# Whole token rows scattered into expert pages, and an expert sum done on TensorE

## The chip, the cores and the metric

The kernel runs on one core of one Trainium2 chip. The metric is device time in microseconds, the median of three runs. The profile is of one execution of its own, whose span and whose time stand beside each other below.

## The reference

4096 tokens of 256 numbers pass two layers, all in float32. The first is a state space layer: a projection, a short convolution, a scan in chunks of 32 tokens, a gate, an output projection and the residual. Then `x2 = layernorm(attention) + x`, and the second layer works on `xm = layernorm(x2)`:

```python
probs = softmax(xm @ gate_w.T)                      # 64 experts
topk_w, topk_idx = top_k(probs, 6); topk_w = topk_w / sum(topk_w)
routed = sum over the token's 6 experts e of  weight_e * (silu(xm @ w1[e].T) @ w2[e].T)   # 256 -> 176 -> 256
shared = (silu(g) * u) @ shared_down.T              # g, u: 256 -> 352
out = x2 + layernorm(routed + shared)
```

## The kernel before, in words

Each engine has its own instruction stream, written out by hand, and engines wait for each other on semaphores. The program is six blocks, one after the other; between two blocks all engines meet, and a block made with `loop_semaphores` has VectorE add a start value (`LEAD` = 4) to each of its semaphores first and clear them all at the end. Inside a loop, `done(n)` is the count at which step n is over, and `done(n, back)` that of `back` steps earlier.

1. `prepare` loads the constants and works out norms and decays. At its end SP fills a DRAM table `places` with blank entries.
2. `scan` runs the state space layer over 32 tiles of 128 tokens. SP loads one input tile in each round.
3. `route` handles 8 groups of 4 tiles: both layer norms, the router's logits, the six largest, the shared expert, and each token's place in its expert's list. VectorE finds those places (`find_places`), and GpSimd writes the token's number there with 24 indirect DMAs in each group (`scatter_group`, one for each tile and choice, 128 entries of 4 bytes). `xm` goes to DRAM as `xm_rows`, in token order, and a token's six weights stay in SBUF as `weight`. At the end of a group GpSimd waits until its scatters have landed.
4. `tables` counts each expert's tokens in tiles of 128, lists which expert and which piece of its list belongs to each tile, scatters the last group, gathers the lists and turns them.
5. `experts` goes over the tiles of all experts, 228 here, in 57 rounds of `WIDE` = 4. Stages of one round step: GpSimd gathers the 128 token rows of tile n+7 (line 1454) and scatters the results of tile n into `y_rows` (line 1460); TensorE turns tile n+3 (1484), multiplies tile n+2 by w1 (1496), turns the hidden rows of n+1 (1506) and multiplies n by w2 (1514); ScalarE does `tanh(n+2)` (1583), `keep_hT(n+1)` (1588) and `ys(n)` (1600), in that order; VectorE does `keep_xT(n+3)` (1552), copies the indices of tile n+7 (1542), `silu(n+2)` (1557) and copies the scatter targets of tile n (1547). SP loads the weights of an expert when an earlier one's buffer is free. TensorE reads the tile's expert number into a register (line 1426) ahead of each multiplication by w1; such a read is `value_load`.
6. `combine` goes over the 32 tiles again: SP loads the six result rows of each of 128 tokens (768 KB), VectorE sums them with six multiply-adds, each waiting for the last (line 1650), then come the statistics (1656), ScalarE's norm (1694), the sum with `x2` (1675) and the store.

Streams are in order: an instruction that waits holds all behind it on its engine.

Of the kernel before, what the change touches and what calls it, by code (L numbers as in the profile page):

```python
# [5 lines left out]
F32 = mybir.dt.float32  # L6
# [24 lines left out]
REGION = B * T + 128  # L31

BLANK = REGION // 32
assert NE * REGION % (128 * BLANK) == 0
# [41 lines left out]
def prepare(nc, once, c, src, res, kept, x_tiles, places, xm_rows):  # L76
# [12 lines left out]
    names = ("early_loaded late_loaded later_loaded cleared blanked w_dt_scaled a_exp weights_scaled "  # L89
# [3 lines left out]
    with ExitStack() as ctx:  # L93
# [24 lines left out]
        @block.sync  # L118
        def _(sp):
            def load(g):  # L120
                if g >= X:
                    sp.wait_ge(s["normed"], g - X + 1)
                sp.dma_start(xin[:, g % X], group(x_tiles, g)).then_inc(x_loaded[g % X], 16)

            for g in range(X):
                load(g)
            for name in late:
                sp.dma_start(c[name][:], src[name]).then_inc(s["late_loaded"], 16)
            for g in range(X, NG):
# [3 lines left out]
            parts_of_places = places.rearrange("(a p r) o -> a p (r o)", p=128, r=BLANK)  # L133
            sp.wait_ge(s["cleared"], 1)
            sp.wait_ge(s["later_loaded"], 16 * len(later))
            for part in parts_of_places:
                sp.dma_start(part, c["blank"][:]).then_inc(s["blanked"], 16)
            sp.dma_start(xm_rows[B * T:B * T + 128, :], kept["zero"][:]).then_inc(s["blanked"], 16)
            sp.wait_ge(s["late_loaded"], 16 * len(late))
            sp.wait_ge(s["blanked"], 16 * (NE * REGION // (128 * BLANK) + 1))  # L140
# [91 lines left out]
        def _(pool):  # L232
# [9 lines left out]
            nc.gpsimd.memset(kept["zero"][:], 0.0).then_inc(s["cleared"], 1)  # L242
# [132 lines left out]
def scan(nc, c, res, kept, x_tiles):  # L375
# [9 lines left out]
             "y_scaled y_both y_gated y_sq out_done ms_eps rms xl attn x_loaded0 x_loaded1 pool_passed")  # L385
    with loop_semaphores(nc, names) as s, ExitStack() as ctx:
# [484 lines left out]
def route(nc, once, c, tok, x_tiles, xm_rows, places):  # L871

    names = ("x_loaded0 x_loaded1 a_stats a_mean_var a_var a_rstd a_nbias a_norm x2 b_stats b_mean_var b_var b_rstd "
             "b_nbias xm turned xm_turned logits top_max exps inv_sum probs top8 top_idx top_f top_sum top_inv "
             "weights scatters_done sel0 sel1 sel2 sel3 sel4 sel5 pos_done pos_kept slots_f slots xm_stored0 xm_stored1 dve_passed pool_passed "
             "gu0 gu1 gu2 gate_tanh0 gate_tanh1 gate_tanh2 silu0 silu1 silu2 h0 h1 h2 down down_kept before0 run0 run1 run2 run3")
    with loop_semaphores(nc, names) as s, ExitStack() as ctx:
        def sb(name, shape, dt=F32):
            return ctx.enter_context(nc.sbuf_tensor(name, shape, dt))
        xin = sb("p3_x", [128, 2, GT, H])
        an = sb("p3_an", [128, 2, GT, H])  # L890
        xm = sb("p3_xm", [128, 2, GT, H])
        xmT = sb("p3_xmT", [128, 2, KH, GT * TILE])
        st = sb("p3_st", [128, 2, 2, GT, 6])
        mv = sb("p3_mv", [128, 2, 2, GT, 2])
        small = sb("p3_small", [128, 2, 12, GT])
# [3 lines left out]
        idf = sb("p3_idf", [128, 2, GT, 8])  # L899
# [10 lines left out]
        turn, rt, gbank, ubank, cnt = banks[0:2], banks[2], banks[3:5], banks[5:7], banks[7]  # L910
        blocks = [(b, min(128, SI - 128 * b)) for b in range(SB)]

        cleared = once("route_cleared")
        with nc.Block() as block:
            @block.vector
            def _(dve):
                nc.vector.memset(runs[:], 0.0).then_inc(cleared, 1)
                dve.wait_ge(cleared, 1)

        block = ctx.enter_context(nc.Block())  # L920

        def tile_of(a, n):
            return a[:, bass.ds(n, 1), :].rearrange("p a b -> p (a b)")

        def group_of(a, n):
            return a[:, bass.ds(n * GT, GT), :]

        @block.sync
        def _(sp):
            with sp.Fori(0, NG // 2) as it:  # L930
                for q in range(2):
                    n = 2 * it + q
                    sp.wait_ge(s["x2"], done(n, 2))
                    sp.dma_start(xin[:, q], group_of(x_tiles, n)).then_inc(s[f"x_loaded{q}"], 16)
                for q in range(2):
                    n = 2 * it + q
                    sp.wait_ge(s["xm"], done(n))
                    sp.dma_start(xm_rows[bass.ds(n * GT * TILE, GT * TILE), :].rearrange("(t p) h -> p t h", p=128), xm[:, q])\
                        .then_inc(s[f"xm_stored{q}"], 16)
            for q in range(2):  # L940
                sp.wait_ge(s[f"xm_stored{q}"], 16 * (NG // 2) + LEAD)

        @block.vector
        def _(dve):
            def variance(n, q, w, src, a_stats, a_mean_var, a_var):

                for t in range(GT):
                    last = nc.vector.bn_stats(st[:, q, w, t, :], tile_of(src, n * GT + t))
                last.then_inc(s[a_stats], 1)
                wait_alone(dve, s[a_stats], done(n), s["dve_passed"])  # L950
                for t in range(GT):
                    last = nc.vector.bn_aggr(mv[:, q, w, t, :], st[:, q, w, t, :])
                last.then_inc(s[a_mean_var], 1)
                dve.wait_ge(s[a_mean_var], done(n))
                nc.vector.tensor_scalar(small[:, q, 3 * w], mv[:, q, w, :, 1], EPS, None, ALU.add).then_inc(s[a_var], 1)

            def nbias(n, q, w, a_rstd, a_nbias):

                dve.wait_ge(s[a_rstd], done(n))
                nc.vector.scalar_tensor_tensor(small[:, q, 3 * w + 2], mv[:, q, w, :, 0], -1.0, small[:, q, 3 * w + 1],  # L960
                                               ALU.mult, ALU.mult).then_inc(s[a_nbias], 1)

            def add_attention(n, q, it):

                dve.wait_ge(s["a_norm"], done(n))
                dve.wait_ge(s[f"x_loaded{q}"], 16 * it + 16 + LEAD)
                nc.vector.tensor_tensor(group_of(tok["x2"], n), an[:, q], xin[:, q], ALU.add).then_inc(s["x2"], 1)
                wait_alone(dve, s["x2"], done(n), s["dve_passed"])

            def largest_logit(n, q):  # L970
                dve.wait_ge(s["logits"], done(n))
                nc.vector.tensor_reduce(small[:, q, 6], rt[:, 0:GT * NE].rearrange("p (a b) -> p a b", a=GT),
                                        mybir.AxisListType.X, ALU.max, negate=True).then_inc(s["top_max"], 1)

            def hidden(n, q, b):

                rows, r = blocks[b][1], (q * SB + b) % 2
                dve.wait_ge(s[f"gate_tanh{b}"], done(n))
                nc.vector.scalar_tensor_tensor(gt[0:rows, q, b, :], gt[0:rows, q, b, :], 1.0, gbank[r][0:rows, :],
                                               ALU.add, ALU.mult).then_inc(s[f"silu{b}"], 1)  # L980
                dve.wait_ge(s[f"silu{b}"], done(n))
                nc.vector.tensor_tensor(hT[0:rows, q, b, :], gt[0:rows, q, b, :], ubank[r][0:rows, :], ALU.mult)\
                    .then_inc(s[f"h{b}"], 1)

            def choose(n, q):

                dve.wait_ge(s["exps"], done(n))
                nc.vector.reciprocal(small[:, q, 8], small[:, q, 7]).then_inc(s["inv_sum"], 1)
                dve.wait_ge(s["inv_sum"], done(n))
                nc.vector.tensor_tensor(ex[:, q], ex[:, q], small[:, q, 8][:, :, None].to_broadcast([128, GT, NE]),  # L990
                                        ALU.mult).then_inc(s["probs"], 1)
                wait_alone(dve, s["probs"], done(n), s["dve_passed"])
# [3 lines left out]
                wait_alone(dve, s["top8"], done(n), s["dve_passed"])  # L996
# [4 lines left out]
            def normalise(n, q):  # L1001

                dve.wait_ge(s["top_idx"], done(n))
                nc.vector.tensor_copy(idf[:, q], idx[:, q]).then_inc(s["top_f"], 1)
                nc.vector.tensor_reduce(small[:, q, 9], top[:, q, :, 0:TOPK], mybir.AxisListType.X, ALU.add)\
                    .then_inc(s["top_sum"], 1)
                dve.wait_ge(s["top_sum"], done(n))
                nc.vector.reciprocal(small[:, q, 10], small[:, q, 9]).then_inc(s["top_inv"], 1)
                dve.wait_ge(s["top_inv"], done(n))
                nc.vector.tensor_tensor(group_of(tok["weight"], n), top[:, q, :, 0:TOPK],  # L1010
# [811 lines left out]
```

## Time and profile before

| | us |
|---|---|
| median of 3 runs | 1911.52 (1911.19 to 1915.54) |
| profiled execution, its own time | 1910.21 |
| its span, first to last instruction | 1908.4 |

| stage | us from the span's start |
|---|---|
| prepare | 0 to 113 |
| scan | 113 to 796 |
| route | 808 to 1127 |
| tables | 1127 to 1167 |
| experts | 1167 to 1775 |
| combine | 1775 to 1908 |

The gaps between stages are the meetings of the engines. Busy time counts the engines' own work; register instructions and the issue of DMAs by SP and ScalarE aren't in it, but stand in the view of a source line, under the engine's name with a q (ACTq, PEldq, SPq). The granted clock is 1.00 at 2.4 GHz and 0.50 at 1.2 GHz; a value between is a mean over a stretch.

### The profile page before, as it was taken

Reading aid. Unit: us, or ns where it says so; the run is one execution under the profiler, and the core shown is the slowest. Engines: PE = TensorE matmul, PEld = TensorE weight load, DVE = VectorE, ACT = ScalarE, POOL = GpSimd, SP = SyncE. Lnnn points to the kernel's source line nnn. Section 1 sums busy time; section 2 is a strip of 40 time slices with the busy share of each in tenths; the row PEclk is TensorE's granted clock in tenths of the full one; section 3 lists DMA queues with packets and bytes.
Section 4 is the critical chain, followed back from the end, with each engine's and each line's share of the span. In section 5 each row is a group of like instructions: output and inputs, shape, how many; then the busy total and the mean of one; then the engine's idle time right before and its main releaser. Section 6 shows DMA issues by size and latency. Waiting matters only on the chain. (4 is left out here: it accounts for less than half of the span.)

```text
span 1908.4 us, 39607 instructions
## 1 busy us (share of the span) xinstructions
PE 1391.6 (73%) x11292; PEld 1056.7 (55%) x11293; DVE 1149.4 (60%) x3627; ACT 774.7 (41%) x2165; POOL 890.1 (47%) x914
## 2 busy tenths in 40 slices
PE   4669999999999999567466623888888888887000
PEld 4547776776777777344344312666666666666000
DVE  3448988998989889356566631333333333333698
ACT  3546656656655655223122201333333333333011
POOL 5112232232223223006776755777777777777000
PEclk9979999999989989768778855999999999999555
DMA  4100000000000000010110002444444444443674
GB/s 137 56 6 7 8 5 5 8 5 5 8 5 5 9 5 7 6 61 12 34 44 11 12 1 85 140 142 146 137 152 139 139 142 140 149 147 103 218 242 165
DMA packets 68168, 136.13 MB, mean 71 GB/s; under 512 B 19617, under 2 KB 39586, under 8 KB 68130
## 3 DMA queue, kind: packets, MB, share of 16 engines
q1 hardware_dynamic: 36912, 69.60, 11.9%
q0 software_dynamic: 28624, 61.48, 9.9%
q10 hardware_dynamic: 2594, 4.60, 0.6%
q8 instruction: 17, 0.28, 0.1%
q14 instruction: 21, 0.17, 0.0%
HBM read 95.51 MB, written 40.11 MB: 71 GB/s over the span
## 5 line engine op out<-in xcount | busy, mean ns | idle before, releaser
L1496 PE MATMUL p_h<-p_w,p_xT 128*128 x920 | 198.5, 339 | 89.0 <-DVE p_xT L1552 40.1
L1454 POOL DMA_INDIRECT p_xe<-xm_rows,p_idx x235 | 226.3, 963 | 75.0 <-issue 69.8
L1460 POOL DMA_INDIRECT y_rows<-p_y,p_to x228 | 224.7, 986 | 69.8 <-issue 32.0
L699 POOL TENSOR_TENSOR small<-small,c_minus_half 128x1 f32<-128x1 f32 x32 | 17.6, 550 | 498.4 <-DVE small L818 498.4
L1514 PE MATMUL p_y<-p_w,p_hT 88*128 x912 | 234.8, 380 | 0.0
L1557 DVE SCALAR_TENSOR_TENSOR p_h<-p_th,p_h 128x176 f32<-128x176 f32 x230 | 77.7, 338 | 253.4 <-ACT p_th L1583 246.3
L1264 POOL DMA_INDIRECT places<-own,scatter_to x192 | 189.7, 988 | 72.9 <-issue 56.7
L1496 PEld LDWEIGHTS p_h<-p_w,p_xT 128*128 128x128 f32 x920 | 138.5, 191 | 138.2 <-issue 136.3
L1583 ACT ACTIVATE p_th<-p_h 128x176 f32<-128x176 f32 x230 | 72.9, 317 | 316.3 <-PE p_h L1496 315.8
L635 ACT ACTIVATE xbd<-xdt 32x128 f32<-32x128 f32 x512 | 157.0, 307 | 68.2 <-DVE xdt L765 62.6
L1552 DVE COPY p_xT<-p_turn 128x256 f32<-128x256 f32 x231 | 98.1, 425 | 136.1 <-PE p_turn L1484 135.2
L1514 PEld LDWEIGHTS p_y<-p_w,p_hT 88*128 88x128 f32 x912 | 155.2, 190 | 12.2
L719 DVE SCALAR_TENSOR_TENSOR acc<-xw,c_conv_w,acc 128x128 f32<-128x128 f32 x480 | 146.8, 356 | 22.4 <-ACT acc L604 17.8
L693 POOL TENSOR_TENSOR v<-r_dAp,c_until 128x512 f32<-128x512 f32 x128 | 149.1, 1194 | 0.0
L1600 ACT ACTIVATE p_y<-p_y 128x256 f32<-128x256 f32 x228 | 87.4, 383 | 111.0 <-PE p_y L1514 108.6
L495 PE MATMUL ring<-v,c_later 128*128 128x512 f32 x256 | 124.8, 612 | 0.4 <-DVE v L780 0.4
L780 DVE TENSOR_TENSOR v<-ring,cbm 128x512 f32<-128x512 f32 x128 | 85.1, 689 | 26.2 <-ACT ring L626 22.9
L1484 PE MATMUL p_turn<-c_ident,p_xe 128*128 128x128 f32 x462 | 90.5, 278 | 13.5 <-DMA p_xe<-xm_rows,p_idx 13.4
L1200 PE MATMUL p_bank<-c_ident,p_xm 128*128 128x128 f32 x64 | 15.0, 412 | 107.4 <-ACT p_xm L1137 107.4
L1506 PE MATMUL p_ht<-c_ident,p_h 128*88 128x128 f32 x458 | 87.8, 274 | 0.0
L1588 ACT ACTIVATE p_hT<-p_ht 88x256 f32<-88x256 f32 x229 | 86.9, 380 | 0.1
L1484 PEld LDWEIGHTS p_turn<-c_ident,p_xe 128*128 128x128 f32 x462 | 63.6, 143 | 41.1 <-DMA p_xe<-xm_rows,p_idx 20.3
(215 smaller groups left out, 2934.3 us busy)
## 6 DMA issues: line engine op xcount, KB each, us to landing
p_y<-y_rows SPq DMA_DIRECT2D x32, 768.0 KB, 4.5
p_w<-in_w SPq DMA_DIRECT2D x128, 176.0 KB
p_x<-in_x SPq DMA_DIRECT2D x16, 512.0 KB, 4.3
xin<-in_x SPq DMA_DIRECT2D x32, 128.0 KB, 2.1
xm_rows<-p_xm SPq DMA_DIRECT2D x8, 512.0 KB, 3.0
out<-p_res ACTq DMA_DIRECT2D x8, 512.0 KB, 4.9
p_xe<-xm_rows,p_idx POOLq DMA_INDIRECT x235
y_rows<-p_y,p_to POOLq DMA_INDIRECT x228
```

The costliest lines, as they stand in the source:

```text
L495: nc.tensor.matmul(ring[ch % 2][:], c["later"][:], v[:, q, ch].rearrange("p a b -> p (a b)"), start=True, stop=True).then_inc(s[f"d{ch}"], 1)
L635: last = nc.scalar.activation(xbd[CH * h:CH * h + CH, q, ch, :, P * h:P * h + P], src, ACT.Copy)
L693: last = nc.gpsimd.tensor_tensor(v[:, q, ch], dA[:, :, None].to_broadcast([128, HG, CH]), c["until32"][:, None, :].to_broadcast([128, HG, ...
L719: last = nc.vector.scalar_tensor_tensor(acc[:, b], xw[:, q, b, :, k:k + HALF], c["conv_w"][:, b, k:k + 1], acc[:, b], ALU.mult, ALU.add)
L1264: nc.gpsimd.indirect_dma_start(tok["places"], bass.IndirectOffsetOnAxis(ap=tok["scatter_to"][:, q, t, k:k + 1], axis=0), tok["own"][:, q, ...
L1454: pool.indirect_dma_start(xe[:, q], None, xm_rows, bass.IndirectOffsetOnAxis(ap=idx[:, q], axis=0))\
L1460: pool.indirect_dma_start(y_rows, bass.IndirectOffsetOnAxis(ap=to[:, q], axis=0), ys[:, q], None)\
L1484: last = nc.tensor.transpose(ps_x[q % 2][:, k * TILE:(k + 1) * TILE], xe[:, q, k * 128:(k + 1) * 128], c["ident"][:])
L1496: last = nc.tensor.matmul(ps_h[q % 2][:, 0:EI], xT[:, q % 2, k * TILE:(k + 1) * TILE], w1[:, bass.ds(buffer, 1), k * EI:(k + 1) * EI].rear ...
L1506: last = nc.tensor.transpose(ps_t[q % 2][0:EK, k * TILE:(k + 1) * TILE], hh[:, q % 2, k * EK:(k + 1) * EK], c["ident"][:])
L1514: last = nc.tensor.matmul(ps_y[q % 2][:, 0:H], hT[:, q % 2, k * TILE:(k + 1) * TILE], w2[:, bass.ds(buffer, 1), k * H:(k + 1) * H].rearran ...
L1552: nc.vector.tensor_copy(xT[:, q % 2], ps_x[q % 2][:, 0:KH * TILE]).then_inc(s["xT"], 1)
```

## The change

- **Rows instead of numbers.** `route` makes a row of 274 floats for each token: `xm`, its six experts, six result places plus one, and six weights times 0.5. The 24 indirect DMAs of a group (`scatter_rows`) now write whole rows of 1096 bytes to `x_rows`, which is cut into 112 pages of 512 rows. An expert's first page is its own; further ones are handed out as counts grow, in new VectorE work inside `find_places`. `xm_rows` and `places` are gone.
- **Blank rows.** `x_rows` is filled with blanks first, in `scan`: four DMAs of 112 partitions by 4384 bytes in each of the 32 rounds, issued by SP. The blanks' source is set by GpSimd in `prepare`, where the fill of `places` is gone.
- **Route written out.** The loop over groups is unrolled without `loop_semaphores`, the norms run two and three groups ahead, and GpSimd doesn't wait any more for a group's scatters to land before the next.
- **Tables.** They list a page number and an expert number for each tile; nothing is gathered or turned. The lists go through DRAM to one partition, and for the experts' numbers to all 128.
- **Experts.** GpSimd's gathers are gone. ScalarE reads the page number of tile n+7 into a register and issues a plain load of 128 rows (`load_x`), after VectorE is through with tile n+3. VectorE picks each row's place and weight by comparing its six experts with the tile's (`pick`, two instructions that also sum over the row) and makes the scatter targets from it (`targets`, two instructions with a wait between them). The two index copies are gone. `ys(n)` is scaled by each row's weight.
- **Combine.** TensorE adds the shared row and the six result rows by seven multiplications with the identity into PSUM, four groups deep; VectorE keeps the statistics and the last sum.

```diff
+PAGE = GT * TILE
+PAGES = NE + B * T * TOPK // PAGE
...
+                    for j in range(4):
+                        sp.dma_start(blank_rows[bass.ds(4 * n + j, 1)].rearrange("a p r -> (a p) r"),
+                                     kept["fill"][0:112].rearrange("p a b -> p (a b)")).then_inc(s["filled"], 16)
+            sp.wait_ge(s["filled"], 16 * 4 * NT + LEAD)
...
+                nc.vector.tensor_tensor(full[:], cnt[:, GT * NE:], limit[:], ALU.is_gt).then_inc(s["full"], 1)
+                nc.vector.tensor_tensor(past[:], rank, each(limit), ALU.is_ge).then_inc(s["past"], 1)
+                dve.wait_ge(s["full"], n + 1)
+                nc.vector.tensor_tensor_scan(prefix[:], one[:], full[:], 0.0, ALU.mult, ALU.add).then_inc(s["prefix"], 1)
+                nc.vector.tensor_tensor(pos[:, q], rank, each(base), ALU.add).then_inc(s["ranked"], 1)
...
+            for n in range(NG):
+                rstd(n + 3, 0, "a_var", "a_rstd")
+                if n:
+                    pool.wait_ge(s["slots"], n)
+                    scatter_rows(nc, tok, n - 1, range(0, 3))
+                rstd(n + 2, 1, "b_var", "b_rstd")
+                if n:
...
+def scatter_rows(nc, tok, n, tiles):
+
+    r = n % 4
...
-            nc.gpsimd.indirect_dma_start(tok["places"], bass.IndirectOffsetOnAxis(ap=tok["scatter_to"][:, q, t, k:k + 1], axis=0),
-                                         tok["own"][:, q, t, k:k + 1], None).then_inc(tok["scattered"][q], 16)
-
-
-def tables(nc, once, c, tok, places, tab_dram):
+            nc.gpsimd.indirect_dma_start(tok["x_rows"], bass.IndirectOffsetOnAxis(ap=tok["scatter_to"][:, r, t, k:k + 1], axis=0),
+                                         tok["row"][:, r, t, :], None).then_inc(tok["scattered"][n], 16)
...
-            def gather(n, q):
-                wait_alone(pool, s["rows"], done(n), s["pool_passed"])
-                pool.indirect_dma_start(xe[:, q], None, xm_rows, bass.IndirectOffsetOnAxis(ap=idx[:, q], axis=0))\
-                    .then_inc(x_loaded[q], 16)
...
-                    gather(WIDE * it + q + WIDE + 3, (q + 3) % WIDE)
...
+            def pick(n, q):
+
+                expert = tok["expert"][:, bass.ds(n, 1)]
+                dve.wait_ge(s["y_kept"], done(n, WIDE))
+                nc.vector.scalar_tensor_tensor(picked[:, q, 0], xe[:, q, H:H + TOPK], expert, xe[:, q, H + TOPK:H + 2 * TOPK],
+                                               ALU.is_equal, ALU.mult, accum_out=target_f[:, q]).then_inc(s["target"], 1)
+                nc.vector.scalar_tensor_tensor(picked[:, q, 1], xe[:, q, H:H + TOPK], expert, xe[:, q, H + 2 * TOPK:ROW],
+                                               ALU.is_equal, ALU.mult, accum_out=weight[:, q]).then_inc(s["weight"], 1)
+
+            def targets(n, q, round_of_q):
+
+                dve.wait_ge(s["target"], done(n))
+                nc.vector.scalar_tensor_tensor(blank[:, q], target_f[:, q], 0.0, c["blank"][:, q:q + 1], ALU.is_equal, ALU.mult)\
+                    .then_inc(s["target_kept"], 1)
+                dve.wait_ge(s["target_kept"], done(n))
+                dve.wait_ge(y_scattered[q], 16 * round_of_q + 16)
+                nc.vector.scalar_tensor_tensor(to[:, q], blank[:, q], -1.0, target_f[:, q], ALU.add, ALU.add)\
+                    .then_inc(s["targets"], 1)
...
                     keep_xT(n + 3, (q + 3) % WIDE)
-                    rows(n + 3 + WIDE, (q + 3) % WIDE)
                     silu(n + 2, (q + 2) % WIDE)
                     targets(n, q, it)
+                    pick(n + 3, (q + 3) % WIDE)
...
+            def load_x(n, q):
+
+                page = act.value_load(tok["page"][0:1, bass.ds(n, 1)], min_val=0, max_val=PAGES * PAGE // 128 - 1)
+                act.dma_start(xe[:, q], pages[bass.ds(page, 1)].rearrange("a p r -> (a p) r")).then_inc(s[f"x_loaded{q}"], 16)
...
                     tanh(n + 2, (q + 2) % WIDE)
                     keep_hT(n + 1, (q + 1) % WIDE)
+                    act.wait_ge(s["weight"], done(n + 3))
+                    act.wait_ge(s["turned"], done(n + 3))
+                    load_x(n + 3 + WIDE, (q + 3) % WIDE)
                     act.wait_ge(s["y"], done(n))
                     act.wait_ge(y_scattered[q], 16 * it + 16)
-                    nc.scalar.activation(ys[:, q], ps_y[q % 2][:, 0:H], ACT.Copy, scale=0.5).then_inc(s["y_kept"], 1)
+                    nc.scalar.activation(ys[:, q], ps_y[q % 2][:, 0:H], ACT.Identity, scale=weight[:, q]).then_inc(s["y_kept"], 1)
...
+        @block.tensor
+        def _(pe):
+            for n in range(NT):
+                g, t = n // GT, n % GT
+                pe.wait_ge(loaded[n % WIDE], 16 * (n // WIDE + 1))
+                if g >= 4 and t == 0:
+                    pe.wait_ge(s["norm"], g - 3)
+                nc.tensor.matmul(total[g % 4][:, t], c["ident"][:], tok["shared"][:, n, :], start=True, stop=False)
+                for k in range(TOPK):
+                    last = nc.tensor.matmul(total[g % 4][:, t], c["ident"][:], yg[:, n % WIDE, k, :], start=False,
+                                            stop=(k == TOPK - 1))
+                last.then_inc(s["summed"], 1)
...
-                    if g and t == 1:
-                        nbias(g - 1)
-                    if g and t == 2:
-                        result(g - 1)
                 stats(g)
+                if g:
+                    nbias(g - 1)
+                    result(g - 1)
```

## Rows read from the trace of the kernel before

**Rows 1.** Busy us by stage: PE, PEld, DVE, ACT, POOL, clock, DMA share, GB/s.
```profile
113.00:796.00 683.00, 639.04 (x7584) 480.52 (x7584) 587.40 (x1216) 411.48 (x1152) 183.53 (x192) 0.96 0.02 6
808.00:1127.00 319.00, 191.28 (x610) 126.38 (x610) 193.58 (x1010) 73.89 (x200) 183.21 (x184) 0.75 0.09 27
1185.00:1762.00 577.00, 488.60 (x2725) 394.69 (x2723) 201.36 (x908) 223.16 (x682) 439.42 (x451) 1.00 0.44 140
1775.00:1908.00 133.00, 0.00 (x0) 0.00 (x0) 115.76 (x280) 16.59 (x32) 9.24 (x8) 0.50 0.66 221
```

**Rows 2.** Timeline of the expert stage, GpSimd: start, length, and idle time before it.
```profile
1402.68 0.96 POOL L1454 DMA_INDIRECT p_xe<-xm_rows,p_idx  x1 [0.30 <-issue]
1403.94 0.98 POOL L1460 DMA_INDIRECT y_rows<-p_y,p_to  x1 [0.30 <-DVE p_to L1547]
```

**Rows 3.** Timeline of the first expert tiles: TensorE, ScalarE, VectorE.
```profile
1185.95 0.32 ACT L1583 ACTIVATE p_th<-p_h 128x176 f32<-128x176 f32 x1 [0.35 <-PE p_h L1496]
1186.30 0.34 DVE L1557 SCALAR_TENSOR_TENSOR p_h<-p_th,p_h 128x176 f32<-128x176 f32 x1 [0.46 <-ACT p_th L1583]
1187.06 0.76 PE L1496 MATMUL p_h<-p_w,p_xT 128*128 x4
1187.87 1.03 PE L1514 MATMUL p_y<-p_w,p_hT 88*128 x4
...
1188.96 0.76 PE L1496 MATMUL p_h<-p_w,p_xT 128*128 x4
```

**Rows 4.** Line 1430, register read of `rounds`: nanoseconds min/median/max, first and last start.
```profile
L1430 ACTq TENSOR_LOAD <-rounds x1: 482/482/482, 1182.5 to 1182.5; - x1
L1430 ACTq FUSED_REGOPS  x1: 180/180/180, 1183.0 to 1183.0; - x1
```

**Rows 5.** Line 1426, TensorE's register read for each tile, 1300 to 1700.
```profile
L1426 PEldq TENSOR_LOAD <-tile x156: 296/308/666, 1301.5 to 1697.3; - x156
```

**Rows 6.** Line 1438, a weight load issued by SP with a computed address.
```profile
L1438 SPq FUSED_REGOPS  x11: 122/123/123, 1306.7 to 1396.5; - x11
...
L1438 SPq DMA_DIRECT2D p_w<-in_w x11: 360/360/361, 1306.9 to 1396.7; - x11
```

**Rows 7.** Timeline of tables, VectorE: two small instructions, the second waiting for the first.
```profile
1132.69 0.15 DVE L1353 CAST p_expert<-p_cell 128x1 int32<-128x1 f32 x1
...
1132.88 0.15 DVE L1354 TENSOR_SCALAR p_expert<-p_expert 128x1 int32<-128x1 int32 x1
```

**Rows 8.** Groups by line, 935:973, VectorE: busy us, mean ns, idle.
```profile
L1049 DVE SCALAR_TENSOR_TENSOR p_junk<-c_expert,p_idf,p_pos 128x64 bf16<-128x64 f32 x24 | 5.1, 281 | 0.0
```

**Rows 9.** Timeline, ScalarE: four plain copies, and four with per-partition bias and scale.
```profile
1108.62 1.21 ACT L1166 ACTIVATE shared<-p_bank 128x256 f32<-128x256 f32 x4 [15.14 <-PE p_bank L1228]
...
1891.44 2.07 ACT L1694 ACTIVATE p_acc<-p_acc,p_small 128x256 f32<-128x256 f32 x4 [13.18 <-DVE p_small L1668]
```

**Rows 10.** Timeline, GpSimd: a group of route begins, the next, and tables begins.
```profile
897.90 1.04 POOL L1100 TENSOR_TENSOR p_small<-p_small,c_minus_half 128x4 f32<-128x4 f32 x1 [4.10 <-DVE p_small L955]
...
935.41 1.04 POOL L1100 TENSOR_TENSOR p_small<-p_small,c_minus_half 128x4 f32<-128x4 f32 x1 [4.42 <-DVE p_small L955]
...
1127.14 0.96 POOL L1264 DMA_INDIRECT places<-own,scatter_to  x1 [13.58 <-SPq L1278]
```

**Rows 11.** Timeline, VectorE: the route stage's first instruction.
```profile
807.91 0.11 DVE L917 MEMSET run<- 128x64 f32 x1 [12.30 <-PEq L63]
```

**Rows 12.** Timeline: head and tail of the expert stage.
```profile
1172.79 0.98 POOL L1454 DMA_INDIRECT p_xe<-xm_rows,p_idx  x1 [0.31 <-issue]
...
1761.65 0.38 ACT L1600 ACTIVATE p_y<-p_y 128x256 f32<-128x256 f32 x1 [0.49 <-PE p_y L1514]
...
1767.23 0.98 POOL L1460 DMA_INDIRECT y_rows<-p_y,p_to  x1 [0.30 <-issue]
```

**Rows 13.** Timeline of the combine stage, VectorE: its first sum, its last statistics.
```profile
1779.67 0.48 DVE L1650 SCALAR_TENSOR_TENSOR p_acc<-p_y,weight,shared 128x256 f32<-128x256 f32 x1 [18.36 <-DMA p_y<-y_rows]
...
1898.57 1.41 DVE L1656 BATCH_NORM_STATS2 p_st<-p_acc 128x6 f32<-128x256 f32 x4
```

More of the change, by code:

```diff
@@ L920, in route, with group, choices @@
         block = ctx.enter_context(nc.Block())
[L922 to L926, printed above, removed]
+        def group(a, n):
+            return a[:, n * GT:(n + 1) * GT, :]
+        def choices(n):
+            return row[:, n % R, :, H:H + TOPK]
         @block.sync
         def _(sp):
[L930 to L941, printed above, removed]
+            for n in range(NG):
+                if n >= 2:
+                    sp.wait_ge(s["x2"], n - 1)
+                sp.dma_start(xin[:, n % 2], group(x_tiles, n)).then_inc(x_loaded[n % 2], 16)
@@ new lines, in _ @@
+            nc.vector.tensor_copy(tok["page_id"][:, 0, :], c["expert"][:]).then_inc(s["cleared"], 1)
+            variance_a(0)
+            variance_a(1)
+            nbias_a(0)
+            variance_a(2)
+            second_input(0)
+            nbias_a(1)
+            nbias_b(0)
+            second_input(1)
+            for n in range(NG):
+                nbias_b(n + 1)
+                nbias_a(n + 2)
+                variance_a(n + 3)
+                largest_logit(n)
+                hidden(n, 0)
+                choose(n)
+                second_input(n + 2)
+                normalise(n)
+                hidden(n, 1)
+                mark(n)
+                hidden(n, 2)
+                find_places(n)
@@ L1302, in _ @@
         def _(pe):
[L1303 to L1306 removed]
+            nc.tensor.matmul(ps[:], c["all"][:], tok["run"][:], start=True, stop=True).then_inc(s["counted"], 1)
         @block.vector
@@ L1371, in _ @@
+            last.then_inc(s["floats_ready"], 1)
+            nc.vector.memset(tok["freed"][:, 0:WB], 0)
+            nc.vector.tensor_copy(tok["freed"][:, WB:NE], end[0:1, 0:NE - WB])
+            then(nc.vector.tensor_scalar(first[0:1, 0, 0:1], end[0:1, NE - 1:NE], 3.0, None, ALU.add))
+            then(nc.vector.tensor_copy(tok["rounds"][:], first[0:1, 0, 0:1]))
+            then(nc.vector.tensor_scalar(tok["rounds"][:], tok["rounds"][:], 2, None, ALU.logical_shift_right))
         @block.gpsimd
@@ L1372, in _ @@
         def _(pool):
[L1374 to L1379 removed]
+            scatter_rows(nc, tok, NG - 1, range(GT))
@@ L1400, in experts @@
+            act.wait_ge(s["ints_stored"], 16)
+            act.dma_start(tok["tile"][:, 0:MAXT], tab_ints[0:1, :]).then_inc(s["ints_loaded"], 16)
+            act.dma_start(tok["page"][:, 0:MAXT], tab_ints[1:2, :]).then_inc(s["ints_loaded"], 16)
+            act.wait_ge(s["ints_loaded"], 32)
+def experts(nc, once, c, tok, dram, x_rows, y_rows):
     WIDE = 4
-    x_loaded = [once(f"expert_x_loaded{q}") for q in range(WIDE)]
+    U32 = mybir.dt.uint32
     y_scattered = [once(f"expert_y_scattered{q}") for q in range(WIDE)]
@@ L1403, in experts @@
     blank_targets = once("expert_blank_targets")
-    names = ("w_loaded rows turned xT h tanh silu h_turned hT y y_kept targets pool_passed")
+    names = ("w_loaded x_loaded0 x_loaded1 x_loaded2 x_loaded3 turned xT h tanh silu h_turned hT y y_kept "
+             "target weight target_kept targets pool_passed act_passed")
     with loop_semaphores(nc, names) as s, ExitStack() as ctx:
@@ L1588, in keep_hT @@
                 nc.scalar.activation(hT[:, q % 2], ps_t[q % 2][0:EK, 0:2 * TILE], ACT.Copy).then_inc(s["hT"], 1)
+            for n in range(WIDE):
+                load_x(n, n)
             tanh(0, 0)
-            tanh(1, 1)
+            for n in range(WIDE - 1):
+                if n == 1:
+                    tanh(1, 1)
+                act.wait_ge(s["weight"], done(n))
+                act.wait_ge(s["turned"], done(n))
+                load_x(n + WIDE, n)
             keep_hT(0, 0)
@@ L1729, in build @@
-            scan(nc, c, res, kept, dram["x"])
-        tok = {"places": places, "scatter_to": sb("scatter_to", [128, 2, GT, TOPK], mybir.dt.uint32),
-               "own": sb("own", [128, 2, GT, TOPK]),
-               "scattered": [once(f"scattered{q}") for q in range(2)],
+            prepare(nc, once, c, src, res, kept, dram["x"])
+            scan(nc, c, res, kept, dram["x"], x_rows)
+        tok = {"x_rows": x_rows, "scatter_to": sb("scatter_to", [128, 4, GT, TOPK], mybir.dt.uint32),
+               "scattered": [once(f"scattered{n}") for n in range(NG)],
@@ L1738, in build @@
+               "page": sb("page", [1, MAXT + 8], mybir.dt.int32), "expert": sb("expert", [128, MAXT + 8]),
+               "page_key": sb("page_key", [128, NG + 1, NE]), "page_id": sb("page_id", [128, NG + 1, NE]),
                "freed": sb("freed", [1, NE], mybir.dt.int32), "rounds": sb("rounds", [1, 1], mybir.dt.int32)}
-        route(nc, once, c, tok, dram["x"], xm_rows, places)
-        tables(nc, once, c, tok, places, tab_dram)
-        experts(nc, once, c, tok, dram, xm_rows, y_rows)
+        with ExitStack() as inner:
+            tok["row"] = inner.enter_context(nc.sbuf_tensor("row", [128, 4, GT, ROW], F32))
+            route(nc, once, c, tok, dram["x"], x_rows)
+            tables(nc, once, c, tok, tab_ints, tab_floats)
```

701 lines of the change are left out of this document (353 added, 348 removed).

## The prediction

> **What bounds the kernel now.** I read the busy time of each stage first. The scan keeps TensorE busy for 639 of 683 us, so it is TensorE's. Route keeps no engine much over 60%. In the expert stage TensorE is busy for 489 of 577 us at a full clock and GpSimd for 439. Combine is VectorE's, 116 of 133 us [rows 1]. GpSimd's share misleads. Its timeline shows that between two indirect DMAs there is a gap of 0.30 us, and that gap is not slack. A tile needs one gather and one scatter, 0.96 + 0.30 + 0.98 + 0.30 = 2.54 us, back to back [rows 2]. The stage's first tiles show what the others can do while seven gathers are still in stock: TensorE starts the multiplication by w1 at 1187.06 and again at 1188.96, so it needs 1.90 us a tile [rows 3]. From the first result on, the 228 tiles take 2.54 us each, and GpSimd's issue of DMAs sets that.
>
> In route GpSimd takes 37.51 us a group (897.90 to 935.41), and 4.1 to 4.4 of them are a wait: it drains its scatters, VectorE then finishes the places and only after that begins the next norm [rows 10]. After the last group it stands for 13.58 us until the table stage begins [rows 10]. In combine VectorE's sums run from 1779.67 to 1898.57 without a break, 119 us [rows 13].
>
> **Experts, the part that decides.** The gathers leave GpSimd, so its share of a tile falls to 0.98 + 0.30 = 1.28 us and it binds no more. TensorE could go at 1.90. But the change closes a new ring through two in-order streams. In one round ScalarE's order is tanh(n+2), keep_hT(n+1), the wait for VectorE's weight of n+3, load_x(n+7), ys(n), and then tanh(n+3). VectorE's order is keep_xT(n+3), silu(n+2), targets(n), pick(n+3). So tanh(n+2) frees silu(n+2); behind silu stand targets(n) and pick(n+3); pick frees load_x(n+7); behind that stands ys(n), and behind ys(n) the next tanh. Nothing can run ahead of this ring, so a tile takes at least its sum:
>
> - tanh's start to silu's start 0.35, silu 0.34 [rows 3].
> - targets: two instructions on one column, the second waiting for the first, 0.19 from start to start, and 0.15 for the second [rows 7].
> - pick: two instructions with a sum over the row. The same form on 64 columns takes 5.1 / 24 = 0.21 each [rows 8]; on six columns it lies between the 0.15 of a one-column instruction and that. With 0.21 VectorE's side is 1.45; with 0.15, and a tenth off for overlapping starts, 1.24. I take 1.40.
> - load_x on ScalarE: the register read took 0.48 there once and its check 0.18 [rows 4]; TensorE's read for each tile has a median of 0.31 [rows 5]; I take 0.40. An address 0.12 and the issue 0.36 [rows 6]. Gaps between them can be nothing, or the 0.30 that GpSimd shows between its DMAs [rows 2]; I take 0.09. Sum 1.15, bounds 0.97 and 1.44.
> - ys(n) to the next tanh: a plain copy of this shape takes 1.21 / 4 = 0.30, one with a bias and a scale for each partition 2.07 / 4 = 0.52 [rows 9]. It gets a scale and no bias: 0.43.
>
> The ring is 1.40 + 1.15 + 0.43 = 2.98 us, with 2.51 and 3.41 as bounds. Against 2.54 that is 0.44 more in 227 rounds: +100 us (-7 to +197). The Trainium skill (DMA: Bandwidth & Descriptors, section "Latency and other measured facts") puts the floor of a tensor_load at about 600 ns. By that the ring would be 3.18 and the whole time some 1995; the rows above, at 0.31 and 0.48, speak against it, and I keep to them.
>
> Head and tail: the first gather is issued at 1172.79, behind four scatters of zeros; ScalarE can load at once, but the first weights still have to come, so -5. At the end the last scatter starts at 1767.23 though its tile was ready by 1761.65, since gathers of blank tiles stand between [rows 12]: -5.
>
> **Route and tables.** GpSimd still issues 24 scatters a group. The rows are 1096 bytes instead of 4, but the scatter of 1024-byte results takes 0.98 [rows 2] against the 0.96 of four bytes [rows 10], so I give the size nothing: 24 x 1.26 + 2 x 1.24 (the norms' powers) = 32.7 us. VectorE has 193.6 / 8 = 24.2 us of work a group [rows 1] and gets some 16 small instructions for the pages, about 5 us [rows 7, 8], and waits of about 4 that stay. I take 34 a group, six periods, 6 x 3.5 = -21. The first places come some 4 later, for the page work and more norms ahead. Most of the 13.58 goes, as no drain and no clearing of semaphores stands there: -10. The gather of lists and the turning after the last scatter go: -5, and the table chain, with its way through DRAM, hides behind the last 24 scatters (30 us). Sum -32; I take -30 (-45 to 0, should VectorE be the limit at 37.5). The 12.30 us ahead of route [rows 11] lose the raising of route's semaphores, not the clearing of the scan's: -5 (-9 to 0).
>
> **Scan.** 128 fills of 0.49 MB are 63 MB in 683 us, 92 GB/s. The DMA engines are busy there for 2%, and carry 140 GB/s in the expert stage at 44% [rows 1]. They hide it, and scan's input loads are issued two rounds ahead on the same queue: 0. Without that cover 0.3 us in each of 32 rounds would be +10.
>
> **Combine.** Per tile 7 multiplications of 256 columns, two passes each: 3584 columns. A tile's twelve passes in the expert stage are 2240 columns in 1.90 us, 0.85 ns a column [rows 3]. So 3.04 us a tile, 97 in all at the full clock, 194 at the half, which is what stands there now with TensorE idle [rows 1]. The transfers, 29.4 MB, need 88 us at 221 / 0.66 = 335 GB/s [rows 1] and stay below. I give the first tiles 4 us at the half clock: 101 against 119, -18. The tail grows by 3, since VectorE's last statistics now stand ahead of the norm and store of the group before. Sum -15 (-25 to +78).
>
> **Sum**, against the profiled execution's 1910.2 (1.3 below the median, so the same for this purpose): -5 - 30 - 5 + 100 - 5 - 15 = +40, **1950 us**.
>
> **Rivals.**
>
> - **The ring is shorter than its rows, and the kernel is faster.** All else gives 60 us, so the point that decides is a ring of 2.54 + 60 / 227 = 2.80, or a load_x of 0.97 instead of 1.15, which is its lower bound. If ScalarE's queue goes through load_x without holding ys(n), TensorE's 1.90 is the limit: 227 x -0.64 = -145, so 1705. A ring of 2.6 gives 1864. For it: the relief of GpSimd is certain, and TensorE has shown its pace [rows 3]. Against it: the read, its check, the address and the issue are four separate instructions in ScalarE's and SP's own queues [rows 4, 6]. 0.21.
> - **Gain and loss cancel**, a ring within 2.77 to 2.83: 0.08.
> - **TensorE's clock falls in the expert stage.** It would be busy for 1.90 of 2.98 us, 64%. In route it is busy for 60% at a mean clock of 0.75, in the expert stage for 85% at 1.00 [rows 1]. At 0.75 a tile takes 2.53 and hides in the ring; at 0.50 it takes 3.8, +286, so 2136; alternating, about 3.3 and 2023. 0.07. The Trainium skill (TensorE: Matmul & The Clock Gate, section "HAM oscillation") says that waits between short bursts put the clock back time after time; the route stage agrees with it, at a clock of 0.75.
> - **Combine's sums stay at the half clock**, 194 us: +93 against -18 on top, 2045. For it: the clock there is 0.50 now. Against it: the passes are dense, and the expert stage is at 1.00. 0.04.
>
> **How the numbers follow.** The forecast, a ring above 2.83, gets 0.60. A difference of 0.3%, some 6 us, is about what a measurement here tells from none. Faster 0.21, same 0.08, slower 0.60 + 0.07 + 0.04 = 0.71. The range leaves out a ring below 2.67 and one above 3.29 or a cold TensorE: 1880 to 2020. The forecast's own range is 1917 to 2020.
>
> **What would show it.** In the expert stage: VectorE's pick ends right before ScalarE's load issue, ys follows that issue, tanh follows ys, and a tile takes about 3.0 us; GpSimd idles for more than half of it; TensorE has one gap of about a microsecond in each tile. ScalarE's load line shows a read of 0.3 to 0.5 and an issue of 0.36. In route: 34 us a group. In combine: TensorE dense at 3.0 to 3.4 us a tile. The prediction is wrong if tanh waits for TensorE instead of following ys, if the tile takes under 2.8, or if the scan's tiles get longer than 21.3 us under the fills.

## The result, and the profile after

The changed kernel takes 1945.5 us (median of four, 1942.86 to 1949.38) against 1913.52 for the kernel before (four, 1911.19 to 1915.54): a ratio of 1.0169 [1.0143, 1.0195], 32 us slower. The profiled execution took 1943.25 us, with a span of 1941.4 against 1908.4. The forecast was 1950.

First the busy times by stage (columns as in [rows 1]), of the kernel after: scan, route, experts, combine.

```profile
112.00:791.00 679.00, 634.14 (x7584) 476.33 (x7584) 588.00 (x1216) 411.18 (x1152) 183.56 (x192) 0.97 0.30 99
797.00:1084.00 287.00, 186.08 (x626) 119.02 (x626) 214.35 (x1140) 72.98 (x200) 180.84 (x184) 0.78 0.28 97
...
1142.00:1816.00 674.00, 547.65 (x2694) 386.42 (x2694) 290.60 (x1799) 217.57 (x672) 215.70 (x225) 1.00 0.41 122
...
1826.00:1941.40 115.40, 98.46 (x448) 86.13 (x448) 26.10 (x88) 15.44 (x32) 8.09 (x8) 0.93 0.73 255
```

In the expert stage GpSimd's share has fallen to a third, and no engine has taken its place: TensorE is busy for 81% of the time, less than the 85% before [rows 1]. That is the sign of a ring, a stage in which everybody waits for somebody. The timeline of one of its tiles (start, length, and idle time before it; ScalarE, VectorE, ScalarE's load issue, and one multiplication of TensorE) shows it:

```profile
1475.70 1.12 PE L1558 MATMUL p_y<-p_w,p_hT 88*128 x4
...
1477.58 0.31 ACT L1640 ACTIVATE p_th<-p_h 128x176 f32<-128x176 f32 x1
...
1477.92 0.34 DVE L1611 SCALAR_TENSOR_TENSOR p_h<-p_th,p_h 128x176 f32<-128x176 f32 x1 [1.59 <-ACT p_th L1640]
1478.18 0.15 DVE L1601 SCALAR_TENSOR_TENSOR p_blank<-p_targetf,c_blank 128x1 f32<-128x1 f32 x1
...
1478.36 0.16 DVE L1605 SCALAR_TENSOR_TENSOR p_to<-p_blank,p_targetf 128x1 uint32<-128x1 f32 x1
...
1478.48 0.22 DVE L1593 SCALAR_TENSOR_TENSOR p_picked<-p_xe,expert 128x6 f32<-128x6 f32 x1
...
1478.78 0.08 DVE L1595 DVE_READ_ACCUMULATOR p_picked<-p_xe,expert 128x1 f32 x1
...
1479.62 0.34 ACTq L1635 DMA_DIRECT2D p_xe<-x_rows  x1
...
1480.07 0.47 ACT L1667 ACTIVATE p_y<-p_y,p_weight 128x256 f32<-128x256 f32 x1 [1.92 <-PE p_y L1558]
...
1480.44 0.31 ACT L1640 ACTIVATE p_th<-p_h 128x176 f32<-128x176 f32 x1
```

From tanh to tanh, 2.86 us, each of these instructions waits for the one before it. The wait of 1.92 that the view gives to TensorE's `y` is not one for TensorE: that multiplication (line 1558) had begun at 1475.70 and taken 1.12. What held the result copy was ScalarE's own stream. Between pick's end at 1478.86 and the issue at 1479.62 there are 0.76 us with no busy engine in them. The view of the lines 1634 and 1635, ScalarE's queue (lengths in nanoseconds: least, median, most), tells what fills them:

```profile
L1634 ACTq FUSED_REGOPS  x266: 37/94/152, 1301.7 to 1698.3; - x133
L1634 ACTq TENSOR_LOAD <-page x133: 273/278/293, 1301.8 to 1698.0; - x133
L1634 ACTq SEQ_ASSERT  x133: 18/18/18, 1302.3 to 1698.5; - x133
...
L1635 ACTq DMA_DIRECT2D p_xe<-x_rows x133: 344/344/384, 1302.5 to 1698.7; - x133
```

The tanh instructions of five tiles on end show that not every tile takes 2.86:

```profile
1501.58 0.31 ACT L1640 ACTIVATE p_th<-p_h 128x176 f32<-128x176 f32 x1
...
1504.43 0.31 ACT L1640 ACTIVATE p_th<-p_h 128x176 f32<-128x176 f32 x1
...
1507.41 0.32 ACT L1640 ACTIVATE p_th<-p_h 128x176 f32<-128x176 f32 x1
...
1510.70 0.31 ACT L1640 ACTIVATE p_th<-p_h 128x176 f32<-128x176 f32 x1
...
1513.57 0.31 ACT L1640 ACTIVATE p_th<-p_h 128x176 f32<-128x176 f32 x1
```

The intervals are 2.85, 2.98, 3.29 and 2.87. The pattern comes back every four tiles: a round takes 0.55 us more than four tiles of 2.86. The period is that of the loop, so the text calls this the round's turn; no run takes it apart. The mean is 3.00 (first tanh 1129.0, last 1816.6, 229 intervals).

The timelines of route (GpSimd) and of its first instruction (VectorE) answer to [rows 10, 11]. The group shown takes 33.06 us, GpSimd waits for no other engine inside it, 8.82 us are left ahead of the last group's scatters, and the meeting ahead of route takes 6.33:

```profile
796.90 0.11 DVE L1108 MEMSET run<- 128x64 f32 x1 [6.33 <-PEq L71]
...
875.26 1.04 POOL L1143 TENSOR_TENSOR p_small<-p_small,c_minus_half 128x4 f32<-128x4 f32 x1
...
908.32 1.04 POOL L1143 TENSOR_TENSOR p_small<-p_small,c_minus_half 128x4 f32<-128x4 f32 x1
...
1084.21 0.96 POOL L1303 DMA_INDIRECT x_rows<-row,scatter_to  x1 [8.82 <-POOLq L884]
```

In the timeline of combine TensorE begins a tile every 3.02 us; here are the first three starts, and VectorE's last statistics:

```profile
1830.79 1.22 PE L1712 MATMUL p_total<-shared,c_ident 128*128 128x256 f32 x2 [14.91 <-DMA p_y<-y_rows]
...
1835.41 0.59 PE L1712 MATMUL p_total<-shared,c_ident 128*128 128x256 f32 x2
...
1838.43 0.59 PE L1712 MATMUL p_total<-shared,c_ident 128*128 128x256 f32 x2
...
1929.28 1.42 DVE L1730 BATCH_NORM_STATS2 p_st<-p_total 128x6 f32<-128x256 f32 x4 [6.76 <-PE p_total L1714]
```

### The profile page after: what moved, and what is told of

Its sections match the earlier page's. It is cut to its first block and busy times, and to the rows that moved or that the text cites. A ratio compares the mean times of both kernels' runs of the same rounds, so it can differ in the third digit from the quotient of the medians.

```text
span 1941.4 us, 42615 instructions
## 1 busy us (share of the span) xinstructions
PE 1543.3 (79%) x11754; PEld 1127.0 (58%) x11755; DVE 1175.2 (61%) x4493; ACT 770.0 (40%) x2166; POOL 653.6 (34%) x680
## 5 line engine op out<-in xcount | busy, mean ns | idle before, releaser
L1508 POOL DMA_INDIRECT y_rows<-p_y,p_to x228 | 218.6, 959 | 476.1 <-ACT p_y L1667 475.5
L1667 ACT ACTIVATE p_y<-p_y,p_weight 128x256 f32<-128x256 f32 x228 | 107.9, 473 | 462.5 <-PE p_y L1558 326.5
L1558 PE MATMUL p_y<-p_w,p_hT 88*128 x912 | 254.5, 402 | 0.3 <-ACT p_hT L1645 0.3
L1303 POOL DMA_INDIRECT x_rows<-row,scatter_to x192 | 187.9, 978 | 66.1 <-issue 57.3
L1550 PE MATMUL p_ht<-c_ident,p_h 128*88 128x128 f32 x458 | 96.4, 292 | 93.6 <-DVE p_h L1611 93.6
L1550 PEld LDWEIGHTS p_ht<-c_ident,p_h 128*88 128x88 f32 x458 | 38.1, 123 | 149.4 <-DVE p_h L1611 149.1
L1714 PE MATMUL p_total<-p_y,c_ident 128*128 128x256 f32 x384 | 89.1, 382 | 0.0
```

Source lines behind the costliest of these rows:

```text
L1303: nc.gpsimd.indirect_dma_start(tok["x_rows"], bass.IndirectOffsetOnAxis(ap=tok["scatter_to"][:, r, t, k:k + 1], axis=0), tok["row"][:, r, ...
L1508: pool.indirect_dma_start(y_rows, bass.IndirectOffsetOnAxis(ap=to[:, q], axis=0), ys[:, q], None)\
L1550: last = nc.tensor.transpose(ps_t[q % 2][0:EK, k * TILE:(k + 1) * TILE], hh[:, q % 2, k * EK:(k + 1) * EK], c["ident"][:])
L1558: last = nc.tensor.matmul(ps_y[q % 2][:, 0:H], hT[:, q % 2, k * TILE:(k + 1) * TILE], w2[:, bass.ds(buffer, 1), k * H:(k + 1) * H].rearran ...
L1667: nc.scalar.activation(ys[:, q], ps_y[q % 2][:, 0:H], ACT.Identity, scale=weight[:, q]).then_inc(s["y_kept"], 1)
L1714: last = nc.tensor.matmul(total[g % 4][:, t], c["ident"][:], yg[:, n % WIDE, k, :], start=False, stop=(k == TOPK - 1))
```

## The experiments

The theory: a tile of the expert stage takes the sum of the ring tanh, silu, targets, pick, load, result copy, tanh. Rival A: ScalarE's own work is the limit, whatever it waits for. Rival B: the rows are late. Rival C: TensorE is the limit, through its clock. All but one of the kernels are the changed one with the edit shown; ratios are against the kernel before, run on the same chip. "Tile" is from the first to the last tanh over 229, "last stage" from the first load of result rows to the end of the span.

| kernel | median us | ratio | tile us | last stage us |
|---|---|---|---|---|
| before | 1913.52 | 1 | 2.538 | 133.3 |
| after | 1945.50 | 1.0169 [1.0143, 1.0195] | 3.003 | 115.1 |
| page read early | 1804.14 | 0.9448 [0.9431, 0.9465] | 2.381 | 116.7 |
| pick first | 1864.38 | 0.9757 [0.9731, 0.9783] | 2.656 | 116.1 |
| two reads | 2075.48 | 1.0880 [1.0862, 1.0899] | 3.556 | 116.5 |
| three reads (one run) | 2200.17 | | 4.099 | 115.9 |
| load one tile later | 1741.72 | 0.9138 [0.9116, 0.9159] | 2.121 | 115.9 |
| the same, unchecked read | 1734.10 | 0.9086 [0.9048, 0.9123] | 2.075 | 116.2 |
| VectorE's sums | 1950.80 | 1.0211 [1.0166, 1.0257] | 3.002 | 121.5 |
| drain in route | 1952.22 | 1.0221 [1.0178, 1.0264] | 3.003 | 116.5 |
| fills twice | 1945.30 | 1.0185 [1.0141, 1.0229] | 3.002 | 115.2 |
| before, constant factor | 1896.20 | 0.9913 [0.9896, 0.9930] | 2.538 | 121.5 |

**The page read early.**

```diff
+            def read_page(n):
+                return act.value_load(tok["page"][0:1, bass.ds(n, 1)], min_val=0, max_val=PAGES * PAGE // 128 - 1)
...
+                    page = read_page(n + 3 + WIDE)
                     act.wait_ge(s["weight"], done(n + 3))
                     act.wait_ge(s["turned"], done(n + 3))
-                    load_x(n + 3 + WIDE, (q + 3) % WIDE)
+                    load_x(n + 3 + WIDE, (q + 3) % WIDE, page)
```

> ScalarE reads the page number of tile n+7 before it waits for VectorE's weight of tile n+3, instead of behind that wait. By the ring the read, its check and its address (some 0.50 us between the end of pick and the issue) go into a wait of about 0.9 us: a tile falls from 3.00 to 2.50 us, 228 x -0.50 = -114, so about 1832 us. By the rival that the loads land late or that an engine's own work sets the tile, the order of the read changes nothing: 1945 us.

A tile falls by 0.62 us, where 0.50 was expected, and the kernel is 5.5% faster than before. Its timeline:

```profile
1403.73 0.31 ACT L1643 ACTIVATE p_th<-p_h 128x176 f32<-128x176 f32 x1
...
1404.92 0.08 DVE L1595 DVE_READ_ACCUMULATOR p_picked<-p_xe,expert 128x1 f32 x1
...
1405.17 0.34 ACTq L1638 DMA_DIRECT2D p_xe<-x_rows  x1
...
1405.62 0.47 ACT L1671 ACTIVATE p_y<-p_y,p_weight 128x256 f32<-128x256 f32 x1 [1.32 <-DVE p_picked L1595]
...
1405.99 0.31 ACT L1643 ACTIVATE p_th<-p_h 128x176 f32<-128x176 f32 x1
```

Between pick and the issue there are now 0.17 us instead of 0.76, and the ring is still shut: 2.26 in this tile. The same instructions on the same engine, in another order, are worth 0.6 us a tile; rivals A and C leave no room for that.

**Pick first.**

```diff
+                dve.wait_ge(s["targets"], done(n, WIDE))
...
-                    targets(n, q, it)
                     pick(n + 3, (q + 3) % WIDE)
+                    targets(n, q, it)
```

> VectorE does pick(n+3) ahead of targets(n), with one more wait that has long been met. Nothing is added to or taken from any engine. By the ring 0.30 us of targets leave the way from silu to the load: 2.70 us a tile, -68, so about 1877 us. By a rival in which ScalarE's own stream (tanh, hidden copy, load, result copy) is the limit and not what it waits for, no change: 1945 us.

The tile falls by 0.35 us (0.30 was expected), with not one instruction of ScalarE changed. So the ring runs through VectorE's order, and ScalarE's own work is not the limit: rival A falls.

**Two and three reads.** One or two lines like this one ahead of the read that is used:

```diff
+                act.value_load(tok["page"][0:1, bass.ds(n, 1)], min_val=0, max_val=PAGES * PAGE // 128 - 1)
```

> ScalarE reads the page number twice, and uses the second. By the ring the second read with its check adds 0.45 to 0.50 us to each of 228 tiles: +103 to +114, 2048 to 2060 us. If the time of the load's instructions is hidden, as by the rival of late transfers, 1945 us.

> The changed kernel with the page number read three times. The second read cost 0.55 us a tile; by the ring the third costs as much again: 4.11 us a tile, 1945 + 2 x 130 = 2205 us, and TensorE, which gets ever less to do in a tile, must not matter even if its clock falls. If the fallen clock (0.93 at two reads) begins to set the tile, it is longer than 4.2 us, and tanh waits for TensorE instead of following the result copy.

The first added read costs 0.553 us a tile, above the 0.45 to 0.50 expected, the second 0.543. The windows of the expert stage, of two reads and then of three:

```profile
1142.00:1943.00 801.00, 585.03 (x2713) 419.00 (x2711) 291.70 (x1801) 214.79 (x675) 215.64 (x226) 0.94 0.34 103
```

```profile
1150.00:2070.00 920.00, 649.77 (x2692) 471.60 (x2690) 289.92 (x1793) 213.84 (x672) 215.24 (x225) 0.83 0.29 90
```

TensorE's clock does fall, to means of 0.94 and 0.83 between the levels 1.00 (2.4 GHz) and 0.50 (1.2 GHz), as its pauses in each tile grow. It costs nothing that the tile shows: in the timeline of three reads tanh still follows the result copy.

```profile
1505.07 0.47 ACT L1669 ACTIVATE p_y<-p_y,p_weight 128x256 f32<-128x256 f32 x1 [3.52 <-issue]
1505.44 0.31 ACT L1642 ACTIVATE p_th<-p_h 128x176 f32<-128x176 f32 x1
```

**The load one tile later.** The prologue loads one tile less and the last wait counts one load less; in the loop:

```diff
-                    act.wait_ge(s["weight"], done(n + 3))
-                    act.wait_ge(s["turned"], done(n + 3))
-                    load_x(n + 3 + WIDE, (q + 3) % WIDE)
+                    act.wait_ge(s["weight"], done(n + 2))
+                    act.wait_ge(s["turned"], done(n + 2))
+                    load_x(n + 2 + WIDE, (q + 2) % WIDE)
```

> In the step of tile n ScalarE loads tile n+6 instead of n+7, into the buffer of tile n+2, whose pick was done one step earlier. The wait for VectorE is met before ScalarE comes to it, so the ring is open: a tile takes TensorE's 1.90 us or ScalarE's own stream, 2.0 to 2.2 with the loop's turn, so 228 x -0.8 to -1.0 = 1717 to 1763 us, say 1740. If transfers land late, a lead shorter by one tile makes it no faster than 1945 us.

1741.72 us: the ring is open, and the kernel is 8.6% faster than before. Of its waits between 1200 and 1550 (total us, times, longest) two lines count:

```profile
ACT p_th L1640 <- PE p_h L1540: 21.0, 62, 0.8
...
PEld p_turn L1528 <- DMA p_xe<-x_rows: 0.2, 1, 0.2
```

Now tanh waits for TensorE, 62 times. In the whole of the changed kernel it did so twice (line 1640, us and times):

```profile
  PE p_h L1540: 74.5, 2
```

Both lie ahead of 1139, and the clock after that was 1.00 in the stage: rival C falls. A row transfer is waited for once here, for 0.2 us, with a lead one tile shorter, and the changed kernel's waits between 1139 and 1820 name none. Rival B falls.

**The same with an unchecked read.**

```diff
-                page = act.value_load(tok["page"][0:1, bass.ds(n, 1)], min_val=0, max_val=PAGES * PAGE // 128 - 1)
+                page = act.value_load(tok["page"][0:1, bass.ds(n, 1)])
```

> The load one tile later, and the page number read without the check of its bounds, which is some 0.17 to 0.2 us of ScalarE's stream for each tile. If that stream (2.0 us) is what is left as the limit of a tile, -39 to -45 against the load one tile later alone (1742): about 1700 us. If TensorE's 1.90 us is, no change.

The tile falls by 0.046, a quarter of the 0.17 that leaves ScalarE's stream, and the intervals of the two ratios overlap. So ScalarE is at most a part of what is left. Single tiles of both kernels take TensorE's 1.90 [rows 3]; the mean lies above it. In the unchecked kernel the four places of a round have medians of 1.91, 1.91, 2.02 and 2.32 (starts of tanh, 1140 to 1600), so most of the excess comes back with the round; what it is made of was not separated.

**VectorE's sums in the last stage, and the kernel before with a constant factor.** The first puts the last stage of the kernel before, with the factor 1.0, into the changed one; the second, whose edit is shown, changes one operand of the kernel before and leaves the router's weights out of the sum:

```diff
-                    nc.vector.scalar_tensor_tensor(acc[:, g % 2, t], yg[:, n % WIDE, k, :], tok["weight"][:, n, k:k + 1],
+                    nc.vector.scalar_tensor_tensor(acc[:, g % 2, t], yg[:, n % WIDE, k, :], 1.0,
```

> The changed kernel with the last stage of the kernel before: VectorE sums the shared row and the six result rows, with the factor 1.0 as the rows come weighted; TensorE has nothing there. By the sum's term (TensorE 97 us and a start at half clock, VectorE 119) the last stage gets 15 to 20 us longer: 1960 to 1965 us. By the rival that the six-row loads set that stage in both kernels, no change: 1945 us.

> The kernel before, with the constant 1.0 in the place of the token's weight in the six multiply-adds of the last stage (it leaves the weighting by the router out of the sum). If a factor from a column of SBUF costs the 0.06 us by which those instructions differ between the kernel before (0.485) and the changed kernel with VectorE's sums (0.425), 192 x -0.06 = -11.7: a ratio of 0.994. If that difference came from something else in the changed kernel (where the rows lie, other traffic), no change.

With VectorE's sums the last stage takes 121.5 us, not 133: only 5 to 6 of the 18 us come back, where 15 to 20 were expected. The groups of the last stage by line (busy us, mean ns), of the kernel before:

```profile
L1650 DVE SCALAR_TENSOR_TENSOR p_acc<-p_y,weight,p_acc 128x256 f32<-128x256 f32 x160 | 77.6, 485 | 5.7
```

and of the kernel before with the constant:

```profile
L1650 DVE SCALAR_TENSOR_TENSOR p_acc<-p_y,p_acc 128x256 f32<-128x256 f32 x160 | 68.0, 425 | 5.5
```

The factor from a column costs 60 ns an instruction, 192 x 0.06 = 11.5 us; the kernel before without it has a last stage of 121.5 too. Its ratio says -17 us; the other 5 stand ahead of route, whose first instruction comes at 803.0 instead of 807.9.

**A drain in route.**

```diff
                     scatter_rows(nc, tok, n - 1, range(3, GT))
+                    pool.wait_ge(tok["scattered"][n - 1], 16 * GT * TOPK)
```

> In route GpSimd waits after a group's 24 scatters until they have landed, as it did before the change. If GpSimd's scatters set route's 33 us a group, seven drains of about 2 us come on top: +14, 1959 us. If VectorE's places set it, a drain falls into GpSimd's slack: 1945 us.

From route's start to the first scatter of the expert stage there are 335.5 us instead of 325.0, so +10.5 where +14 was expected. The timeline of GpSimd has the waits:

```profile
885.41 1.04 POOL L1143 TENSOR_TENSOR p_small<-p_small,c_minus_half 128x4 f32<-128x4 f32 x1 [1.80 <-DMA x_rows<-row,scatter_to]
...
919.52 1.04 POOL L1143 TENSOR_TENSOR p_small<-p_small,c_minus_half 128x4 f32<-128x4 f32 x1 [1.59 <-DMA x_rows<-row,scatter_to]
...
988.74 0.96 POOL L1304 DMA_INDIRECT x_rows<-row,scatter_to  x1 [2.48 <-DMA x_rows<-row,scatter_to]
```

The six drains that show as waits take 1.59 to 2.48 us, 11.0 in all, and they are not hidden: GpSimd's scatters set route's pace.

**The fills twice.**

```diff
-                    for j in range(4):
-                        sp.dma_start(blank_rows[bass.ds(4 * n + j, 1)].rearrange("a p r -> (a p) r"),
+                    for j in range(8):
+                        rows = blank_rows if j < 4 else spare_rows
+                        sp.dma_start(rows[bass.ds(4 * n + j % 4, 1)].rearrange("a p r -> (a p) r"),
...
-            sp.wait_ge(s["filled"], 16 * 4 * NT + LEAD)
+            sp.wait_ge(s["filled"], 16 * 8 * NT + LEAD)
```

> The scan issues eight fills a round instead of four, the other four into a second table of the same size that nothing reads: 126 MB instead of 63 MB beside the scan. If the scan hides them, no change: 1945 us. If fills cost something (SP's issue ahead of the input load, or transfers in the way of TensorE's inputs), it is seen doubled; 0.3 us in each of 32 rounds would be +10.

No change. The windows of the scan, with the fills twice, and then of two other kernels whose scan is the changed kernel's word for word (the page read early, the load one tile later):

```profile
112.00:795.00 683.00, 638.54 (x7584) 478.83 (x7584) 588.20 (x1216) 411.25 (x1152) 183.64 (x192) 0.96 0.57 191
```

```profile
112.00:800.00 688.00, 643.18 (x7584) 482.58 (x7584) 587.96 (x1216) 411.53 (x1152) 183.56 (x192) 0.95 0.29 98
```

```profile
112.00:785.00 673.00, 628.50 (x7579) 471.54 (x7578) 587.82 (x1215) 411.20 (x1152) 181.99 (x191) 0.98 0.30 100
```

The windows end where each scan does. 191 GB/s of traffic leave it between the other two, which differ by 15 us with no difference in their code, in step with the granted clock.

## Why the prediction was right

The terms, forecast and measured (profiled executions, from start to start):

| term | forecast | measured | from |
|---|---|---|---|
| to route's first instruction | -5 | -11.0 | 807.9 to 796.9 |
| route and tables | -30 | -34.8 | 359.8 to 325.0 |
| experts, head | -5 | -4.6 | first zero scatter to first tanh, 11.7 to 7.1 |
| experts, ring | +100 | +106.4 | 229 x (3.003 - 2.538) |
| experts, tail | -5 | -4.8 | last tanh to first load of result rows, 14.5 to 9.7 |
| last stage | -15 | -18.2 | 133.3 to 115.1 |
| sum | +40 | +33.0 | 1908.4 to 1941.4 |

**The ring** held as mechanism and as size, and each edit along it moved the tile the forecast way. That 2.98 came out as 3.00 is partly luck: two errors cancel. VectorE's side, put at 1.40, took 1.28 (tanh at 1477.58 to pick's end at 1478.86); the load 1.21 instead of 1.15; the result copy 0.37 instead of 0.43: 2.86. The round's turn, 0.55 in four tiles or 0.14 a tile, was not in the working. The kernel before could not show it: there GpSimd's scatters come every 2.55 to 2.56 us (1401.39 to 1424.41), with no step at a round.

**The page read.** The forecast kept to rows of 0.31 and 0.48 for the read and 0.18 for its check, 0.58. The read is 0.28 here; with its register work it costs 0.55 when added and 0.62 when taken out of the ring. The Trainium skill (DMA: Bandwidth & Descriptors, section "Latency and other measured facts") has a floor of about 600 ns for a tensor_load; the instruction itself is below that here, and the whole read with its check near it.

**Faster** was the rival whose point of decision was a ring of 2.80. No kernel here has that ring; those in which a tile takes 2.66, 2.38 and 2.12 are all faster than before. From the change's own 32 us over 229 tiles, 0.14 a tile, the point comes out at an estimated 2.86.

**TensorE's clock** stayed at 1.00 in the stage (TensorE was busy for 81% of it, where 64% had been forecast from its dense pace of 1.90), and fell only with rings longer than the change's. That rival's remark that a fallen clock would hide in the ring was borne out at 0.94 and 0.83. The Trainium skill (TensorE: Matmul & The Clock Gate, section "HAM oscillation") says that waits between bursts put the clock back; the two kernels with added reads agree, at 0.94 and 0.83, while the changed kernel, which pauses in each tile too, stayed at 1.00.

**Route** is GpSimd's, at 33.06 us in the group shown for 34, as the drain showed. The first places came 1.4 us later, not 4 (first scatter 54.1 and 55.5 after route's start), and 8.82 of the 13.58 us ahead of the last group's scatters stayed, where 3.6 had been expected.

**To route**, the meeting gave 6.0 for the 5 forecast. The other 5 are in the first two stages, and no work of the change: among the kernels with the same first stages route begins anywhere from 792.1 to 806.8. The fills cost nothing.

**The last stage** has the size, and the cause only for a third of it. TensorE's pace is 3.02 for the forecast's 3.04, and of the 4 us for a start at the half clock, which no row stood behind, the first tile shows 1.6 (4.62 us from its start to the next one's, with a granted clock of 0.62 between 1830 and 1835). But 121.5 against 115.1 to 116.7 shows only 5 to 6 us for the move to TensorE. The other 12 come from the factor's move out of VectorE's instructions into ScalarE's scale in the expert stage, which the working didn't count as an edit of its own.

## What to carry to other kernels

When a DMA issue with a computed address is moved to a busy in-order engine, write down what that engine waits for ahead of it and what is queued behind it: here that closed a ring in which no engine is full, and a gain of up to 145 us (2.54 to TensorE's 1.90 in 227 tiles) became a loss of 106. Such a ring is shortened or opened by order alone, with no instruction faster: the register read ahead of the wait gave some 140 us, a load for the buffer that came free one step earlier some 200. Of a term that comes out right, still test the cause; an operand that has changed its kind may be most of it.

## What the runs showed of the hardware

- A register read with its address and bound check takes ScalarE's stream 0.55 us, only half of it in the read itself (0.28).
- VectorE's multiply-add on 128 x 256 takes 0.485 us with a factor from a column and 0.425 with a constant.
- One and the same scan takes 673 to 688 us in different executions, with mean granted clocks of 0.98 to 0.95. This alone can move the kernel by 0.8%.
- In a stage of short bursts TensorE's mean clock was 1.00 at 3.0 us a tile, 0.94 at 3.56 and 0.83 at 4.10, with the same multiplications in each tile.
